# Another order of the six message matmuls of a step in a two-layer graph attention kernel

### Which function is being tuned?

```python
xl = (x @ Wl + bl).reshape(n, HEADS, C)
xr = (x @ Wr + br).reshape(n, HEADS, C)
ee = (eattr @ We).reshape(-1, HEADS, C)
msg = xl[src_a] + xr[dst_a] + ee
score = jnp.einsum('ehc,hc->eh', jax.nn.leaky_relu(msg, NEG_SLOPE), att)
smax = jax.ops.segment_max(score, dst_a, num_segments=n)
ex = jnp.exp(score - smax[dst_a])
denom = jax.ops.segment_sum(ex, dst_a, num_segments=n)
alpha = ex / (denom[dst_a] + 1e-16)
out = jax.ops.segment_sum(alpha[:, :, None] * xl[src_a], dst_a, num_segments=n)
```

### What was edited?

The six message matmuls of a step in the first layer stay the same, with the same operands and the same three output regions. Their order was attributes 0, targets 0, attributes 1, targets 1, attributes 2, targets 2. It becomes attributes 0, targets 0, targets 1, attributes 1, attributes 2, targets 2. Whichever of the two comes first for a tile starts the sum in its region. The second layer's messages are made as before.

```diff
--- before.py
+++ after.py
@@ -843,14 +843,25 @@
                 else:
                     dst = parts[:, :, :, :].rearrange("p w k h -> p (w k h)")[:, bass.ds(win * 3 * H, 3 * H)]
                 turned_hot = hotT[step_slot(b, q)]
-                for j in range(GS):
+                def attributes(j, first):
                     s = q * GS + j
-                    if edge:
-                        out = msg[step_slot(b, q)][:, j * RW:(j + 1) * RW]
-                        pe.matmul(out, attrT[b.slot][:, s * P:(s + 1) * P], t.we[:, :, :].rearrange("k h r -> k (h r)"),
-                                  start=True, stop=False)
-                        ins = pe.matmul(out, turned_hot[:, j * P:(j + 1) * P], dst, start=False, stop=True)
-                    else:
+                    return pe.matmul(msg[step_slot(b, q)][:, j * RW:(j + 1) * RW], attrT[b.slot][:, s * P:(s + 1) * P],
+                                     t.we[:, :, :].rearrange("k h r -> k (h r)"), start=first, stop=not first)
+
+                def targets(j, first):
+                    return pe.matmul(msg[step_slot(b, q)][:, j * RW:(j + 1) * RW], turned_hot[:, j * P:(j + 1) * P], dst,
+                                     start=first, stop=not first)
+
+                if edge:
+                    attributes(0, True)
+                    targets(0, False)
+                    targets(1, True)
+                    attributes(1, False)
+                    attributes(2, True)
+                    ins = targets(2, False)
+                else:
+                    for j in range(GS):
+                        s = q * GS + j
                         ins = pe.matmul(msg[b.slot][:, s * 3 * H:(s + 1) * 3 * H], turned_hot[:, j * P:(j + 1) * P], dst, start=True, stop=True)
                 ins.then_inc(msg_made, 1)
```

### What does the profiler show before the change?

The page is one execution under the profiler, slowest core; times in us unless marked ns, Lnnn a source line. Parts: engine busy times, 40 slices in busy tenths (PEclk is TensorE's granted clock), DMA queues, the critical chain, the costliest instruction groups (busy, mean ns, idle before and its releaser), DMA issues. The chain is left out here.

```text
span 5252.5 us, 98640 instructions
## 1 busy us (share of the span) xinstructions
PE 3924.3 (75%) x22378; PEld 3134.2 (60%) x22379; DVE 3245.4 (62%) x9583; ACT 2919.8 (56%) x8557; POOL 3463.7 (66%) x3607
## 2 busy tenths in 40 slices
PE   1699999999999999999963556555566555555561
PEld 1477777777777777777742455444455444444551
DVE  4467777777777777777776455555555555555546
ACT  1266666666666666666621555555555555555550
POOL 1357777777777777777710577777777777777772
PEclk9689999999999999999976677777767777777775
DMA  3334444444444444444422222222222222222224
GB/s 75 79 81 100 96 104 96 101 98 99 100 96 102 98 100 100 97 103 96 99 36 78 68 59 59 59 59 59 59 59 59 59 59 59 59 59 59 59 59 87
DMA packets 464767, 411.44 MB, mean 78 GB/s; under 512 B 312033, under 2 KB 401988, under 8 KB 464728
## 3 DMA queue, kind: packets, MB, share of 16 engines
q0 software_dynamic: 118400, 261.43, 22.8%
q1 hardware_dynamic: 346328, 149.58, 11.0%
HBM read 394.58 MB, written 16.11 MB: 78 GB/s over the span
## 5 line engine op out<-in xcount | busy, mean ns | idle before, releaser
L693 POOL DMA_INDIRECT gatv_rows<-table,gatv_idx x1770 | 1745.1, 986 | 692.7 <-issue 480.8
L693 POOL DMA_INDIRECT gat_rows<-table,gat_idx x1770 | 1672.5, 945 | 539.5 <-issue 534.9
L852 PE MATMUL gatv_msg<-xr,gatv_hotT 128*128 x3540 | 887.3, 333 | 0.0
L850 PE MATMUL gatv_msg<-we,gatv_attrT 64*128 64x132 f32 x3540 | 872.2, 327 | 10.2 <-DMA gatv_attrT<-in_attrT 5.7
L892 PE MATMUL gatv_agg<-gatv_val,gatv_hot 128*128 128x201 f32 x3540 | 722.0, 341 | 2.5 <-DVE acc L1076 2.5
L892 PE MATMUL gat_agg<-gat_val,gat_hot 128*128 128x144 f32 x3540 | 698.5, 347 | 1.7 <-DVE acc L1076 1.7
L850 PEld LDWEIGHTS gatv_msg<-we,gatv_attrT 64*128 64x128 f32 x3540 | 540.9, 191 | 224.5 <-issue 66.8
L852 PEld LDWEIGHTS gatv_msg<-xr,gatv_hotT 128*128 128x128 f32 x3540 | 535.7, 191 | 225.5 <-issue 10.9
L892 PEld LDWEIGHTS gat_agg<-gat_val,gat_hot 128*128 128x128 f32 x3540 | 630.1, 247 | 5.6 <-issue 2.3
L768 ACT ACTIVATE gatv_hotT<-gatv_hotT_ps 128x384 f32<-128x384 f32 x590 | 288.5, 489 | 612.0 <-PE gatv_hotT_ps L827 605.4
L750 ACT ACTIVATE gat_hot<-iota,gat_place 128x128 f32<-128x128 f32 x1770 | 577.7, 390 | 71.2 <-PE gat_agg L892 60.5
(11 more groups left out here) (290 smaller groups left out, 6473.8 us busy)
## 6 DMA issues: line engine op xcount, KB each, us to landing
gatv_attrT<-in_attrT SPq DMA_DIRECT2D x590, 96.0 KB
gatv_val<-in_attr SPq DMA_DIRECT2D x590, 96.0 KB
gatv_rows<-table,gatv_idx POOLq DMA_INDIRECT x1770
gat_rows<-table,gat_idx POOLq DMA_INDIRECT x1770
gat_res<-resets_r SPq DMA_DIRECT2D x118, 60.5 KB
gatv_res<-resets_r SPq DMA_DIRECT2D x118, 30.2 KB
table<-gatp_stage SPq DMA_DIRECT2D x7, 476.0 KB, 3.1
gatm_own<-table POOLq DMA_DIRECT2D x7, 476.0 KB, 4.4
```

The source lines that it names most:

```text
L693: pool.indirect_dma_start(rows[b.slot][:, j, :], None, lay.table, bass.IndirectOffsetOnAxis(idx[b.slot][:, j:j + 1], 0)).then_inc(gathered ...
L850: pe.matmul(out, attrT[b.slot][:, s * P:(s + 1) * P], t.we[:, :, :].rearrange("k h r -> k (h r)"), start=True, stop=False)
L852: ins = pe.matmul(out, turned_hot[:, j * P:(j + 1) * P], dst, start=False, stop=True)
```

### How long did it take before?

| | |
|---|---|
| time, median of 3 (lowest to highest) | 5258.77 us (5255.47 to 5265.12) |
| span of the profiled execution | 5252.5 us |
| mean granted TensorE clock | 0.842 |
| first layer's loop | about 160 to 2600 us |
| busy over the span | PE 3924.3, PEld 3134.2, POOL 3463.7, DVE 3245.4, ACT 2919.8 us |
| attribute matmuls (L850) | 3540 passes, 872.2 us busy, mean 327 ns |
| target matmuls (L852) | 3540 passes, 887.3 us busy, mean 333 ns |
| gathers of the first layer (L693) | 1770, 1745.1 us busy, mean 986 ns |

### What was expected?

The prediction took the matrix unit to bound the first layer at 4.09 us a step, with gathers next, giving 3.89 us. Saving 0.20 us x 590 steps = 118 us gave 5,141 us, range 5,105 to 5,195 us.

### What happened to the run time?

Faster: a run takes 2.5% less time than it did.

The changed kernel took 5127.08 us (median; 5122.4 to 5132.48) against 5258.43 us before (5255.47 to 5265.12): a ratio of 0.9748 with a 95% interval of 0.9734 to 0.9762, or 131 us less.

A forecast was written before the change was run, and what follows sets the result against it.

The forecast's parts named there:

- What bounds the kernel: First layer's steady part: the matrix unit sets the pace, busy for all 500 us shown, at 4.09 us a step.
- what a change of row count costs: First layer's messages: each change between 64-row and 128-row weights costs 0.20 us; two fewer save 0.40 us a step.
- the gathers come next: First layer: gathers limit the gain, so the new pace is 3.80 to 3.95 us, likeliest 3.89, saving 0.20 us a step.
- gather term: First layer: a gather is busy 0.985 us plus 0.27 us of issue, so three take at least 3.77 us a step.
- only the neighbouring targets saved their 0.20 us: First layer's messages: alternative account in which the matrix unit alone stands at 3.89 us a step; the sum hardly changes.
- The way to a slower kernel: Matrix unit, idle at times, is granted 0.9 instead of 0.99: step 4.06 us plus waits, about 5,294 us; slower: chance 0.06.
- The way to no change: First layer's messages: the 0.20 us belong to the attribute matmul itself and the order of writing one output; chance 0.06.

### Why was the prediction right?

The forecast was 5,141 us and the time was 5127.08 us.

- **What bounds the kernel.** The forecast took TensorE as the limit of the first layer, not the gathers. With a third of that layer's gathers left out the old order took 5254.36 us against 5259.64 us with all of them, and TensorE was busy for all of 500 us in both. TensorE set the pace before.
- **The main cause: what a change of row count costs.** The new order has two changes fewer between matmuls with 64-row and with 128-row weights in each step. The forecast priced one at 0.20 us, from the distance between a target load and the next attribute load (0.42 us) and that between a target load and the next transposes, which have 128 rows too (0.22 us). After the change the stretch from the first attribute load of a step to its transposes is 1.94 us instead of 2.32 us: 0.19 us for each of the two. This is what made the kernel 131 us faster. That the row count and not the order is the price was shown with the old order and the attributes' matmuls padded with zeros to 128 rows: the loads then follow each other after 0.22 us, and the kernel took 5153.82 us against 5259.64 us. The Trainium skill (TensorEngine Tiling (Array Packing), Key Properties) says "Mode switching requires drain", of a change between tilings of the array, 64-row tiling among them. The traces fit with it if an ordinary matmul with 64 rows counts as such a tiling, which no run here shows; the 0.19 to 0.20 us are this case's.
- **What held the rest back.** The saved 0.38 us a step would be 224 us over 590 steps. The forecast said that the gathers come next and let 0.20 us a step through; 0.22 us came. This is shown: with every third gather of the first layer left out, the same reordering took the kernel from 5254.36 to 5046.36 us, 208 us instead of 131. In the changed kernel the gather engine's busy time and the 0.30 us between two gathers fill 489 to 496 of 500 us.
- **The size of the gather term.** The forecast put three gathers at 3 x (0.985 + 0.27) = 3.77 us at least. Both of its terms were a little off, in opposite directions. The gap is 0.30 us behind each gather, also behind those that the profile counts as waits for a buffer, and a gather took 0.971 us in the changed kernel: 3 x 1.271 = 3.81 us. The measured step was 3.88 us and the forecast 3.89 us. The remaining 0.07 us were not worked out in the forecast, which chose a value within 3.80 to 3.95 us; that it met the step within 0.01 us is luck. By the forecast's own sum that range of steps is 5,088 to 5,176 us, and the stated 5,105 to 5,195 us does not follow from it; the measured time lies in both.
- **What the time alone would not have told.** The forecast noted that 3.89 us would also come out if only the neighbouring targets saved their 0.20 us, with TensorE still the limit. The time fits both accounts. The timeline decides: the neighbouring attributes save 0.20 us as well, and TensorE is idle for 19 of 500 us.
- **The way to a slower kernel.** It was that TensorE's granted clock falls once it has idle time. In the changed kernel it stayed at 0.99 to 1.00 in the steady part of the first layer, with TensorE busy for 481 of 500 us. The risk was real: with the attributes padded to 128 rows TensorE was busy for 433 of 500 us and was granted 0.92, and that kernel took 27 us more than the changed one, though it needs less of TensorE; how much of this the clock costs was not separated.
- **The way to no change.** It was that the 0.20 us belongs to the attribute matmul or to the order of writing one output. Both are out: two neighbouring attribute matmuls take 0.65 us together with the change behind them (0.22 + 0.42), and the old order with 128 rows pays nothing.

### What carries over to other kernels?

Read the distance from one weight load to the next, not the length of a matmul, and ask where it jumps; here it doubled at each change between 64 and 128 rows. Count such changes over the whole sequence, the small matmuls ahead of and behind the group included, and lay matmuls of one row count side by side. Before going further, price the next engine by its busy time plus the gap behind each instruction: here it let 131 of 208 us through, and two variants that relieved TensorE more than the change did (all rows padded to 128, and targets ahead of the attributes) ended 27 and 45 us slower than it.

### What did the runs show of the hardware?

Behind a matmul with 60-row weights the load of one with 64 rows followed after 0.05 us in the changed kernel, as if there were no change, and the load of one with 128 rows after 0.20 us in the kernel with the targets ahead of the attributes.

Padding weights and moving operand from 64 to 128 rows with zeros made no load or matmul longer (loads 0.29 to 0.30 us for two passes in either case, the shortest matmul pass 272 ns with 64 rows and 274 ns with 128), and took away the change. The Trainium skill (TensorE: Matmul & The Clock Gate, Why this matters for your kernels) says of a single matmul that 32 rows take the same time as 128. No run here has 32 rows; for 64 rows the traces show the same.

After many stops of TensorE the granted clock fell: it was 0.59 over the 4.04 us that followed a stop of 3.62 us in the kernel padded to 128 rows, and 0.75 over the 6.7 us that hold a stop of 1.75 us and the work behind it in the kernel with the targets ahead of the attributes and a third fewer gathers. It did not after all of them: around a stop of 1.68 us in the kernel with the targets ahead of the attributes and all gathers it stayed at 1.00, and so it did in the changed kernel where the loads stopped for 0.49 and 0.62 us close together. Where it falls, a wait costs TensorE more than its length: behind the stop of 1.75 us the six loads of the sums took 1.69 us instead of 0.98 us.
